# One attention layer computed two query heads at a time, in the row halves of the array

## The diff under test

The stage is replaced by another that does two heads at once, for half of the queries (512) at a time: 8 pairs, 16 units, 128 slots of 128 keys. In a slot the scores of the two heads are plain fp32 matmuls with 64 rows each, one in the upper and one in the lower half of the array's rows, followed by two fp32r matmuls that subtract the maxima. The maxima come from fp32r matmuls in the two row halves, one rounded part only. In the value product the probabilities are now the weights (128 x 128) and the values with a column of ones (65 columns) are what streams, so queries lie in the partitions and no sum on POOL is needed. The outputs are divided, turned back by transposes and projected once per sequence over all heads.

```diff
+            for u in range(n_units):
+                sp.wait_ge(turned, u + 1)
...
+                for c in range(8):
+                    a, q = divmod(c, 4)
+                    row = bias[u % 2][a * D:a * D + 1, q * P:(q + 1) * P].bitcast(F32)
+                    sp.dma_start(row, max_turned[u % 2][c:P:32, :]).then_inc(bias_in[u % 2], 16)
...
+                if kind in ("q", "k"):
+                    b, p = divmod(i, pairs_a_batch)
+                    w = wq[:, 2 * p * D:2 * (p + 1) * D] if kind == "q" else (
+                        wk[:, :] if shared_kv else wk[:, 2 * p * D:2 * (p + 1) * D])
+                    for h in range(2):
+                        last = nc.tensor.matmul(to[:, h, :], w, per.x_cols[:, b * SEQ + h * HALF:b * SEQ + (h + 1) * HALF],
+                                                start=True, stop=True)
...
+                    for a in range(2):
+                        at = slice(a * D, (a + 1) * D)
+                        last = nc.tensor.matmul(to[:, a, :], qr[at, tile:tile + P], kr[at, h * HALF:(h + 1) * HALF],
+                                                start=True, stop=True)
+                elif kind == "turn":
+                    pe.wait_ge(outs_saved, 4 * (i + 1))
+                    flat = to.rearrange("p h c -> p (h c)")
+                    for t in range(QB):
+                        last = nc.tensor.transpose(flat[:, t * P:(t + 1) * P],
+                                                   o_rows[i % 2][:, t, :, :].rearrange("p a e -> p (a e)"), per.ident[:, :])
+                else:
...
+                    for t in range(QB):
+                        for p in range(pairs_a_batch):
+                            last = nc.tensor.matmul(flat[:, t * C:(t + 1) * C], o_cols[:, p, t * P:(t + 1) * P], wo[:, p, :],
+                                                    start=p == 0, stop=p == pairs_a_batch - 1)
...
+            def slot_scores(s):
...
+                for a in range(2):
+                    at = slice(a * D, (a + 1) * D)
+                    nc.tensor.matmul(scores[:, (2 * s + a) % 3, :], kc[at, k * P:(k + 1) * P],
+                                     qc[at, half * HALF:(half + 1) * HALF], start=True, stop=False)
+                for a in range(2):
+                    at = slice(a * D, (a + 1) * D)
+                    nc.tensor.matmul(scores[:, (2 * s + a) % 3, :], pick[at, :], bias[u % 2][at, :],
+                                     start=False, stop=True).then_inc(scores_ready, 1)
+
+            def values(g):
...
+                for k in (2 * j, 2 * j + 1):
+                    for q in range(4):
+                        last = nc.tensor.matmul(outs[:, q * D1:(q + 1) * D1],
+                                                probs[:, (QB * u + k) % RING, a, q * P:(q + 1) * P],
+                                                vr[:, k, a if v_heads == 2 else 0, :],
+                                                start=(k, q) == (0, 0), stop=k == QB - 1, skip_group_check=True)
+                last.then_inc(outs_done, 1)
...
+            for s in plan.slots:
+                for what in plan.uses[s]:
+                    use(what)
+                if 0 <= s < plan.n_slots:
+                    slot_scores(s)
+                if 0 <= s - 5 < plan.n_slots:
+                    values(s - 5)
...
-    attention_stage(nc, per, "L2_attn", "mqa", 8, 64, 64 ** -0.5,
-                    t["L2_attn_Wo"].rearrange("(h d) o -> d h o", d=64),
-                    weights=(lambda i: w_q[:, span(i * 64, 64)], lambda i: w_kv[:, 0:64],
-                             lambda i: w_kv[:, 64:128]), x_init=False)
+    w_o = t["L2_attn_Wo"].rearrange("(p a e) o -> a e p o", a=2, e=64)
+    pair_attention_stage(nc, per, "L2_attn", 4, True, w_q.rearrange("c (h e) -> c h e", e=64), w_kv[:, 0:64],
+                         w_kv[:, 64:128], lambda a: w_o[a], 64 ** -0.5, False)
```

More of the change, by code:

```diff
@@ L2276, in build_network, with __init__, kv, kv_first @@
         store_stage(nc, per, out)
+class PairPlan:
+    def __init__(self, pairs_a_batch, shared_kv):
+        self.per_batch = pairs_a_batch
+        self.n_pairs = BATCH * pairs_a_batch
+        self.n_units = 2 * self.n_pairs
+        self.n_slots = QB * self.n_units
+        self.shared_kv = shared_kv
+        at = {}
+        for n in range(self.n_pairs):
+            first = 2 * QB * n
+            at.setdefault(first - 17, []).append(("q", n))
+            if not shared_kv or n % pairs_a_batch == 0:
+                at.setdefault(first - 15, []).append(("k", n))
+                at.setdefault(first - 10, []).append(("v", n))
+            for u in (2 * n, 2 * n + 1):
+                for m in range(QB):
+                    at.setdefault(QB * u + m - 11, []).insert(0, ("max", u, m))
+            at.setdefault(first + 22, []).append(("turn", n))
+            if n % pairs_a_batch == pairs_a_batch - 1:
+                at.setdefault(first + 24, []).append(("rows", n // pairs_a_batch))
+        self.slots = range(min(at), max(at) + 1)
+        self.uses, self.number = {}, {}
+        for s in self.slots:
+            self.uses[s] = at.get(s, [])
+            for use in self.uses[s]:
+                self.number[use] = len(self.number)
+    def kv(self, n):
+        return n // self.per_batch if self.shared_kv else n
+    def kv_first(self, n):
+        return n // self.per_batch * self.per_batch if self.shared_kv else n
@@ new lines, in pair_attention_stage, with drained, copied, scores_over @@
+def pair_attention_stage(nc, per, name, pairs_a_batch, shared_kv, w_q, w_k, w_v, w_o, scale, x_init):
+    D = 64
+    D1 = D + 1
+    RING = 12
+    plan = PairPlan(pairs_a_batch, shared_kv)
+    n_units = plan.n_units
+    v_heads = 1 if shared_kv else 2
+    HEADS = 2 * pairs_a_batch
+    with Stage(nc, name) as st:
+        wq = st.sb("wq", [C, HEADS * D])
+        wk = st.sb("wk", [C, (2 if shared_kv else HEADS) * D])
+        wv = st.sb("wv", [C, (1 if shared_kv else HEADS) * D])
+        wo = st.sb("wo", [P, pairs_a_batch, C])
+        q_cols = [st.sb(f"q_cols{k}", [P, SEQ]) for k in range(2)]
+        k_cols = [st.sb(f"k_cols{k}", [P, SEQ]) for k in range(2)]
+        q_round = [st.sb(f"q_round{k}", [P, SEQ], F32R) for k in range(2)]
+        k_round = [st.sb(f"k_round{k}", [P, SEQ], F32R) for k in range(2)]
+        v_rows = [st.sb(f"v_rows{k}", [P, QB, v_heads, D1]) for k in range(2)]
+        probs = st.sb("probs", [P, RING, 2, HALF])
+        o_rows = [st.sb(f"o_rows{k}", [P, QB, 2, D]) for k in range(2)]
+        o_cols = st.sb("o_cols", [P, pairs_a_batch, SEQ])
+        pick = st.sb("pick", [P, P], F32R)
+        bias = [st.sb(f"bias{k}", [P, HALF], F32R) for k in range(2)]
+        part_max = st.sb("part_max", [P, 2, 4, 2])
+        neg_max = st.sb("neg_max", [P, 32], F32R)
+        max_turned = [st.sb(f"max_turned{k}", [P, 32]) for k in range(2)]
+        recip = st.sb("recip", [P, 2, 4])
+        scores = st.ps("scores", [P, 3, HALF])
+        outs = st.ps("outs", [P, HALF])
+        work = st.ps("work", [P, 2, 2, HALF])
+        loaded, wo_in, filled_in = st.sem("loaded"), st.sem("wo_in"), st.sem("filled_in")
+        work_filled = st.sem("work_filled")
+        work_drained = [st.sem(f"work_drained{k}") for k in range(2)]
+        scores_ready, exp_done = st.sem("scores_ready"), st.sem("exp_done")
+        outs_done, outs_saved, recip_done = st.sem("outs_done"), st.sem("outs_saved"), st.sem("recip_done")
+        max_cleared, joined, turned = st.sem("max_cleared"), st.sem("joined"), st.sem("turned")
+        bias_in = [st.sem(f"bias_in{k}") for k in range(2)]
+        q_rounded, k_rounded = st.sem("q_rounded"), st.sem("k_rounded")
+        block = st.begin()
+        N_FILLS = 7
+        def drained(eng, n):
+            if n >= 2:
+                eng.wait_ge(work_drained[n % 2], n // 2)
+        def copied(eng, kind, i):
+            n = plan.number[kind, i]
+            eng.wait_ge(work_drained[n % 2], n // 2 + 1)
+        def scores_over(eng, pair):
+            eng.wait_ge(scores_ready, 4 * QB * (pair + 1))
+        def values_over(eng, pair):
+            eng.wait_ge(outs_done, 2 * QB * (pair + 1))
+        @block.sync
+        def _(sp):
+            sp.dma_start(wq[:, :].rearrange("c (h e) -> c h e", e=D), w_q).then_inc(loaded, 16)
+            if shared_kv:
+                for a in range(2):
+                    sp.dma_start(wk[:, a * D:(a + 1) * D], w_k).then_inc(loaded, 16)
+                sp.dma_start(wv[:, :], w_v).then_inc(loaded, 16)
+            else:
+                sp.dma_start(wk[:, :].rearrange("c (h e) -> c h e", e=D), w_k).then_inc(loaded, 16)
+                sp.dma_start(wv[:, :].rearrange("c (h e) -> c h e", e=D), w_v).then_inc(loaded, 16)
+            for a in range(2):
+                sp.dma_start(wo[a * D:(a + 1) * D, :, :], w_o(a)).then_inc(wo_in, 16)
+            sp.wait_ge(filled_in, N_FILLS)
+            for u in range(n_units):
+                sp.wait_ge(turned, u + 1)
+                if u >= 2:
```

(205 more changed lines are left out.)

## What the kernel has to compute

```python
def _L2_attn_ref(x, Wq, Wkv, Wo, norm_w, norm_b, out_norm_w, out_norm_b):
    ...
    DIM_HEAD = 64
    HEADS = 8
    SCALE = DIM_HEAD ** (-0.5)
    xn = layer_norm(x, norm_w, norm_b)
    q = xn @ Wq
    kv = xn @ Wkv
    k, v = (kv[..., :DIM_HEAD], kv[..., DIM_HEAD:])
    q = q.reshape(b, n, HEADS, DIM_HEAD).transpose(0, 2, 1, 3) * SCALE
    sim = jnp.einsum('bhid,bjd->bhij', q, k) * COS_SCALE
    attn = jax.nn.softmax(sim.astype(jnp.float32), axis=-1).astype(sim.dtype)
    out = jnp.einsum('bhij,bjd->bhid', attn, v)
    out = out.transpose(0, 2, 1, 3).reshape(b, n, INNER)
    out = out @ Wo
    return layer_norm(out, out_norm_w, out_norm_b)
```

## Where the time went without the edit

| | before |
|---|---|
| time, median of 3 runs | 3582.82 us |
| span of the profiled execution | 3587.1 us |
| PE busy (matmul) | 3118.0 us, 87% |
| PEld busy (weight load) | 1764.4 us, 49% |
| DVE busy | 1824.6 us, 51% |
| ACT busy | 1239.1 us, 35% |
| POOL busy | 1104.5 us, 31% |

### Its profile

How to read it: one execution, slowest core, us unless ns; L and a number is a source line. 1 busy time by engine, 2 the same in 40 slices (tenths; PEclk the granted TensorE clock), 3 DMA queues, 4 the chain that set the end, 5 groups by cost and what they waited for, 6 DMA issues and landing times. The chain is left out here.

```text
span 3587.1 us, 48335 instructions
## 1 busy us (share of the span) xinstructions
PE 3118.0 (87%) x14997; PEld 1764.4 (49%) x14997; DVE 1824.6 (51%) x4001; ACT 1239.1 (35%) x1974; POOL 1104.5 (31%) x686
## 2 busy tenths in 40 slices
PE   5999999999758997462899994969999999999797
PEld 3344444444336665361455553855555555555444
DVE  4455555555426654323565645555666666666311
ACT  1233333333206664120333431314444444444331
POOL 2000000000014443223466661015555555555400
PEclk6576666666657768695899996979999999999898
DMA  4000000000031001271000000000000000000100
GB/s 133 18 24 18 19 22 18 18 24 18 7 105 40 27 24 40 64 216 46 4 1 2 2 1 15 23 13 3 2 2 1 2 1 2 1 2 1 34 0 12
DMA packets 83610, 90.11 MB, mean 25 GB/s; under 512 B 21069, under 2 KB 64407, under 8 KB 83527
## 3 DMA queue, kind: packets, MB, share of 16 engines
q1 hardware_dynamic: 67478, 66.83, 6.3%
q0 software_dynamic: 4528, 10.70, 1.1%
q10 hardware_dynamic: 11520, 11.54, 1.0%
HBM read 63.22 MB, written 25.17 MB: 25 GB/s over the span
## 5 line engine op out<-in xcount | busy, mean ns | idle before, releaser
L960 DVE TENSOR_REDUCE L_attn_part_max<-L_attn_work 128x1 f32<-128x512 f32 x1280 | 874.0, 691 | 490.9 <-PE L_attn_work L721 486.2
L906 ACT ACTIVATE L_attn_probs<-L_attn_scores 128x1024 f32<-128x1024 f32 x640 | 655.2, 1024 | 1217.5 <-PE L_attn_scores L741 621.0
L680 POOL TENSOR_TENSOR L_attn_prob_sum<-L_attn_prob_sum,L_attn_probs 128x1024 f32<-128x1024 f32 x288 | 683.7, 2374 | 267.2 <-ACT L_attn_probs L906 263.1
L738 PE MATMUL L_attn_scores<-L_attn_queries,L_attn_keys 128*128 128x512 f32 (+1 forms) x1280 | 657.1, 527 | 8.4 <-DMA L_attn_queries_b<-L_attn_max_rows 5.8
L758 PE MATMUL L_attn_outs<-L_attn_probs,L_attn_values 128*32 128x256 f32 (+1 forms) x3584 | 639.2, 564 | 0.0
L738 PEld LDWEIGHTS L_attn_scores<-L_attn_queries,L_attn_keys 128*128 128x128 f32 (+1 forms) x1280 | 263.9, 213 | 259.6 <-issue 165.9
L721 PE MATMUL L_attn_work<-L_attn_keys,L_attn_queries 128*128 128x512 f32 x768 | 347.1, 455 | 39.4 <-DVE L_attn_queries L954 26.7
L205 POOL MEMSET L_norm_power<- 128x16 f32 x8 | 0.9, 114 | 1187.6 <-POOLq L80 1175.7
L721 PE MATMUL L_attn_work<-L_attn_keys_m,L_attn_queries_m 64*128 64x512 f32 x512 | 339.8, 669 | 16.1 <-DVE L_attn_queries L998 10.2
L741 PE MATMUL L_attn_scores<-L_attn_queries_b,L_attn_keys_b 65*128 65x512 f32 x768 | 306.8, 399 | 0.0
L721 PEld LDWEIGHTS L_attn_work<-L_attn_keys,L_attn_queries 128*128 128x128 f32 x768 | 147.4, 192 | 292.4 <-DVE L_attn_part_max L960 202.0
(11 more groups left out here) (284 smaller groups left out, 3747.7 us busy)
## 6 DMA issues: line engine op xcount, KB each, us to landing
L_attn_keys<-L_stack_k SPq DMA_DIRECT2D x64, 128.0 KB, 2.4
L_attn_queries<-L_stack_q SPq DMA_DIRECT2D x64, 128.0 KB, 2.5
L_experts_up<-L_ffn_routed_gate_w SPq DMA_DIRECT2D x48, 128.0 KB, 2.2
L_experts_up<-L_ffn_routed_up_w SPq DMA_DIRECT2D x48, 128.0 KB, 2.4
L_experts_down<-L_ffn_routed_down_w SPq DMA_DIRECT2D x48, 128.0 KB, 2.5
L_stack_q<-L_qkv_qh SPq DMA_DIRECT2D x16, 256.0 KB, 5.1
L_stack_q<-L_qkv_ql ACTq DMA_DIRECT2D x16, 256.0 KB, 5.1
L_attn_keys_m<-L_stack_k SPq DMA_DIRECT2D x32, 128.0 KB, 2.4
```

What stands on the lines that cost most here:

```text
L680: nc.gpsimd.tensor_tensor(prob_sum[b][:, :], probs[:, 0, :] if k == 1 else prob_sum[b][:, :], probs[:, k, :], ALU.add).then_inc(probs_adde ...
L738: last = nc.tensor.matmul(scores[:, bank, cols], keys[b][:, k * P:(k + 1) * P], queries[b][:, cols], start=True, stop=small)
L906: nc.scalar.activation(probs[:, k, :], scores[:, k % 2, :], ACT.Exp, scale=scale).then_inc(exp_done, 1)
L960: nc.vector.tensor_reduce(part_max[:, k // 2, k % 2:k % 2 + 1], work[:, bank, :], AX.X, ALU.max).then_inc(work_drained, 1)
```

## Forecast, written ahead of the run

TensorE was taken to bound the stage; its terms gave 58 to 62 us a pair against 52, so 45 to 75 us more over 8 pairs. Forecast 3640 us, 8 times in 10 between 3595 and 3695; slower 0.80.

## On the chip

Run time went up by 1.9%.

The changed kernel takes 3644.98 us (median of 4 runs, 3636.81 to 3655.77) against 3582.38 us for the one before in the same rounds: ratio 1.0192, 95% interval 1.0162 to 1.0222. It is slower by 62.6 us. The profiled execution spans 3638.2 us (before 3587.1 us).

The account below looks back on a forecast made before the run.

Parts of the forecast that it names:

- values: Value product per pair: 16 groups of 1.01 us plus start-up, 17 us, become 128 two-record matmuls of 65 columns, 28 us.
- scores and subtraction: Scores per pair: 64 fp32r matmuls, 15 us, become 16 slots of fp32 scores plus subtracting the maxima, 20 to 23 us.
- maxima: Maxima per pair: 32 matmuls, 7.6 us, become 16 side-by-side pairs of matmuls, 4 to 5 us.
- query projection: Projecting the queries on TensorE was to fall from 4 us a pair to 2.
- outputs, sums, transposes: Per pair, 16 output and sum matmuls of 0.44 us, 7 us, become transposes and one projection, 2.7 us.
- keys and values: Work on keys and values was to cost about 1 us a pair both before and after.
- TensorE bounds the stage: In the changed stage TensorE was busy 100 of 100 us at clock 1.00; ACT and DVE were to stay below it.
- The price of a narrow matmul: In the value product, about 0.11 us a record even where almost nothing streams, because the weight load sets it.
- The prediction's last step: From pair totals of 58 to 62 us against 52: 6 to 9 us more on each of 8 pairs, 45 to 75 in all.
- heads one after the other: If the row halves did not run side by side for the scores, the kernel would take near 3740 us.
- The rival that counted streamed columns alone: Value matmuls at streaming pace: values near 17 us, a pair about 48, kernel 3550 us; any faster outcome had 0.15.
- The filling of the stage: Filling and draining the stage were to change by a few us.

## Afterwards

### Why the prediction was right

The forecast was 3640 us, slower, between 3595 and 3695; measured were 3644.98 us. The main cause of the slowdown is the new form of the value product: the probabilities became the weights, so every 65 columns of output need two loads of 128 x 128 weights, 256 load records a pair. The product takes 1.93 us a slot, 30.9 us a pair, where four records of 512 columns took 1.01 us. With this product alone put back in the old form (values as weights, with the sums and the division that it needs and without the transposes that it doesn't), the kernel took 3530.0 us against 3587.48 us for the kernel before, 0.9833 (0.9779 to 0.9887); the changed kernel stands at 1.0192.

Point by point, in us of TensorE for a pair of heads of one sequence (start to start in the timelines):

| term | before | foreseen | measured after |
|---|---|---|---|
| values | 17 | 28 | 16 x 1.93 = 30.9 |
| scores and subtraction | 15 | 20 to 23 | 16 x 1.18 = 18.9 |
| maxima | 7.6 | 4 to 5 | 16 x 0.34 = 5.4 |
| query projection | 4 | 2 | about 1.9 |
| outputs, sums, transposes | 7 | 2.7 | about 2.9 |
| keys and values | 1 | 1 | about 1 |
| sum | 52 | 58 to 62 | 61 |

- That TensorE bounds the stage and stays the bound was right: it is busy for 99.55 of the 100 us from 1900 us on, at granted clock 1.00, and from the first score to the end of the stage it waits for about 6 us in all.
- The price of a narrow matmul was the step that all hung on. It was read from the output and single-column matmuls of the kernel before, 0.11 us a record, and put down to their weight loads. That held: 0.12 us with 65 columns, and still 1.90 us for 16 records when only 33 columns were streamed. With one load for each matmul in place of two (fp32r) the product fell to 1.01 us a slot and the kernel to 3531.16 us. Nor is 0.12 us a price of any record: in another stage records with 32 weight columns, three side by side, came to 0.04 us each. The Trainium skill, "TensorE: Matmul & The Clock Gate", section "LDWEIGHTS (loading the stationary operand)", says that a load takes the number of weight columns divided by 1.2 in ns, whatever the rows: 107 ns for 128 columns. This trace roughly agrees where the granted clock is 1.00, with 0.11 us a record before and 0.12 us after. By that rule the 2048 value records cost at least 219 us in the stage (an estimate from the page's figure); by the trace it is 128 x 1.93 = 247 us.
- The value term was about 10% too small (28 us foreseen, 30.9 measured) and the score term 1 to 4 us too large. The two errors nearly cancel, and that the forecast came within 5 us of the measured time is in part luck.
- The prediction's last step was rounded down: its own terms give 6 to 10 us more a pair, 49 to 81 us in all, where it wrote 6 to 9 and 45 to 75. Measured were 8.5 us a pair. The forecast lies inside either.
- That the two heads' fp32 scores run side by side in the row halves was foreseen and held: their four fp32 records of 512 columns and the two fp32r records of the subtraction take 1.18 us together, where four fp32 records of 512 columns over all rows, those of the query projection (start 1943.52 us, next row 1945.43), take 1.91 us. For heads one after the other the prediction named 3740 us without a working. By these rates (1.91 + 2 x 0.24 = 2.39 us a slot) it would have been about 3800 us, an estimate. The Trainium skill, "TensorE: Matmul & The Clock Gate", in the table of the section "Why this matters for your kernels", has small-K matmuls in distinct row groups run concurrently. The trace agrees, with the 1.18 us against 1.91.
- The rival that counted streamed columns alone (3550 us) was refuted by streaming 33 of the 65 value columns with as many matmuls, which left the time at 3642.3 us.
- The filling of the stage was thought to change by a few us. From the first projection to the first score it took 32.6 us and takes 27.4.
- The sum: from the first score to the last projection 418.9 us before and 487.2 after, 68.3 more, less 5.2 of filling, makes 63.1 us; measured were 62.6 for the kernel.

What each of the other parts (row halves, rounded maxima of one part, projection over all heads) earns by itself was not run; together, with the old value product and its sums, they make the stage 44 us shorter than before (452.5 against 496.4 us, from the transposes of the norm in front of it to those of the norm behind it).

### What to carry to other kernels

Before turning a product round, count weight loads and not columns: here each fp32 record with 128 x 128 weights costs at least 0.11 us however little it streams, so the operand to make the weights is the one that serves 512 columns. A layout that saves other engines' work or a few transposes has to be weighed against that, and matmuls with one column in an existing trace give the price beforehand. A change of several parts deserves to be taken apart: here one part cost 108 us (560.2 us for the stage against 452.5 us with the value product in the old form) and hid that the others together had earned 44.

### What was not expected of the hardware

- TensorE can stay at half clock while it is busy without a gap. With the scores made from the rounded (fp32r) queries and keys it ran at 0.50 (1.2 GHz) from 1740 to 1780 us with 40.00 of 40 us busy. Before that, from 1717 to 1725 us, short fp32r matmuls alternated with idle gaps of 0.26 to 1.41 us, and from 1720 us on the clock was at 0.50 too. With plain fp32 scores in the same place the clock stood at 1.00 from 1720 us on. The half clock cost about 27 us of an expected 80, and a lower clock at the end of the stage 7 more.
- With 33 of the 65 value columns streamed the clock fell to 0.50 from 2180 to 2200 us, at the end of the stage, with TensorE busy for 17.97 us of them: the last 64 records of the value product took 13.83 us, where the changed kernel needed 7.33. To the end of the stage 8.6 us were lost this way, more than the narrower streaming had saved. Why the clock was withheld was not tested.
- The price of a narrow record follows the clock: 16 records with 128 x 128 weights and 65 columns took 1.93 us at granted clock 1.00 and 3.60 us at 0.50, 0.12 and 0.23 us each.
- VectorE's reciprocal of 128 x 512 numbers took 3.35 us in the kernel with the old value product and its sums, 6.5 ns a column, where a multiplication of 128 x 256 took 0.42 us in the changed kernel, 1.7 ns a column. It cost little on the path: TensorE waited for VectorE for 3.7 us in that kernel's whole stage.
